# Reciprocal square roots in an adaLN block: from nine Newton instructions on VectorE to an estimate exp(-0.5 ln x) on ScalarE and one Newton step, with the clamp folded into the scaling and a new order of the two rows

## The chip, the cores and the metric

One Trainium2 chip, all 8 cores, each with its own two of the 16 batch rows; the cores exchange nothing. The metric is the device time of the slowest core in microseconds (us), as the median of several executions. A profile shows one execution. Engines in it: PE (TensorE matmuls), PEld (its weight loads), DVE (VectorE), ACT (ScalarE), POOL (GpSimd), SP (SyncE, which issues the DMAs).

## What is computed

Per row of the batch, with x of 512 x 128 (float32 throughout):

```python
sa, ca, ga, sb, cb, gb = modulation(silu(c) @ Wmod)          # ga, gb kept away from zero
h = layernorm(x) * (1 + ca) + sa
x = x + ga * attn(h)         # 16 heads of 64, 8 segments of 64 positions, softmax in a segment
                             # and a running memory over the earlier ones
h = layernorm(x) * (1 + cb) + sb
x = x + gb * ffn(h)

# ffn: two layers of
q, k, v = split(shift(x) @ wqkv)                             # 8 heads of 64
q = q / clip(norm(q), 1e-12) * qs ; k = k / clip(norm(k), 1e-12) * ks   # then rotary factors
x = x + local_attention(q, k, v) @ wo                        # window of 64 and the one before
h = layernorm(shift(x)) * lg + lb
a, g = split(h @ w1 + b1) ; x = x + (a * gelu(g)) @ w2 + b2
```

`layernorm` divides by sqrt(variance + 1e-5). Reciprocal square roots are needed in both places: of 4 variances per partition for each layer norm (4 of these per row), and of 16 squared lengths per partition for q and k of each tile of 128 positions (2 layers x 4 tiles per row).

## The kernel before

Each core works on rows b = 0 and b = 1. A row goes through a stage "A" (layer norm, the first attention) and then a stage "F" (the two ffn layers). Within F a layer runs over four tiles t of 128 positions. A tile is projected (PE, line L689), copied from PSUM and squared by ACT (`f_project`, copies at L1266, squares at L1379), multiplied with the rotary tables by POOL (`f_rotate` on POOL, L1536 and L1539) and summed there for q (L467). DVE sums the squares (L1054), forms the reciprocal roots (`f_lengths`), adds the two halves of k (`f_rotate` on DVE, L467) and scales q and k (`f_scale`, L1088). PE transposes them (L699) and forms scores (L715). DVE masks them and takes the maxima (L1101, L1105), ACT takes the exponentials (L1417), and PE reads the values with them (L726, L739, L748). At the end of a layer come the output projection (L757), a layer norm (`f_statistics`), the hidden layer (L778 on PE, Gelu at L1437 on ACT, L1144 on DVE) and the projection down (L786).

The reciprocal root is all on DVE. `rsqrt(b, n, call)` starts from the integer estimate (L872, `-0.5 * bits + 0x5F3759DF`) and takes three Newton steps of three instructions (L878 square, L882 times -0.5 x, L887 the new estimate). Each of the ten waits on a semaphore for the one before it. For lengths a clamp to 1e-24 comes first (L1060), and the two half sums of k are put between the Newton steps 1 and 2 (`beside`). For a layer norm a memset and an addition of epsilon come first (L897, L902), and after it the four normalising instructions (L907).

Every engine runs its instructions in the order in which they were written. That order is written out by hand: each engine has a generator `row(b)` with the steps of one row, and `in_turns(TURNS, row)` merges the two by a string in which the k-th digit says whose next step comes. There is such a string for SP, PE, DVE, ACT and POOL (786 digits for DVE, 404 for ACT). In the order of before row 0 runs ahead in stage A: when DVE starts the statistics of row 0 for the second layer norm, row 1 still has its last segment of stage A in front of it.

POOL clears the buffers of F for a row (`f_clear`, L1521 to L1524) as soon as the last part of stage A of this row has been added to X. It waits for the same event as DVE's layer norm there (`f_norm`).

The functions that ACT uses are Copy, Relu, Square, Exp and Gelu. Loads of its function table are no part of the source: they are put in when the program is built, and stand in the trace as ACT_TABLE_LOAD with the line of the ACTIVATE behind them.

Of the kernel before, what the change touches and what calls it, by code (L numbers as in the profile page):

```python
# [22 lines left out]
I32 = mybir.dt.int32  # L23
ALU = mybir.AluOpType
ACT = mybir.ActivationFunctionType
# [30 lines left out]
RSQRT_MAGIC = float(0x5F3759DF)  # L56
RSQRT_OPS = 10
# [89 lines left out]
def f_order():  # L147
# [22 lines left out]
    "01001101010010110101")  # L170
PE_TURNS = (
    "0100001111000000001100011000111000001000111000010110001011000110001110011111001111000101000111100011"
    "1000001100111001110111000111000110001110001100111000110001111000110000011100110011100011000110001111"
    "1011110011000111010000111000011010111101111111101001010001110011010010001100100011101010010100111001"
    "1100011100111001101010010110110100010101010111011110000000100010011111100100110101010100010100011111"
    "10001010010110011111110001001111001100110101010101001001011011010110100000010111111011")
DVE_TURNS = (
    "0100000000100000000001001010010010001111110111100111000011110111011000010000000100000111110100010000"
    "0111111111111111110111111001100000000000010000010000101111000000001011111111110111111100000011111011"
    "1010000100010010000000111100100010000111111111111110110000000000101011010111100000010101010111111111"  # L180
    "1111000000000111101011100001011010101010110000000000011001111101011101111101010101011010010010000000"
    "0001111011011111111111101001001010101010000000000000101010111111101011111010111110101100111100110000"
    "0010100000001010001111111111101011100000000110000100000111010101010101010000000111101010101100000001"
    "1111111111011001100010101010111010010010000000011111111111111110101111110000001010000000000101101110"
    "10101010101111111111101010101100110011001100000000000000110111111011111101101001110111")
ACT_TURNS = (
    "0100000000110000101000001111000000111100111110100011100001110000011011100010111101001111100111100010"
    "1010000000101100001011111000011111000010111110111100010000101101000011100010111110001111101111011110"
    "0001000000111001111001011000001100011111101100010000110011010111110110001100101111000010101111110000"
    "0000010110000011111010100010001101100111111110010000010100111111100111011000101110101010000111011100"  # L190
    "0111")
POOL_TURNS = (
    "01001001011000010011111100001001110110001001110110010010110011100101100111000000111101100101110011")


def adaln_block(nc, x, wq, wkv, wout, betas, wqkv, qsc, ksc, wo, lng, lnb, w1, b1, w2, b2, c, wmod,
                ident_d, sel_e_d, mask_d, rot_d, out):
    with ExitStack() as ctx:
# [33 lines left out]
        betg = sb("betg", [P, HH // ZQ, DK])  # L232

# [71 lines left out]
        bn, mv, var, rs, rt = small("bn", NT, 6), small("mv", NT, 2), small("var", 16), small("rs", 16), small("rt", 16)  # L305
        smax, fmax, recO = small("smax", 8), small("fmax", 2, 4), small("recO", 4)
# [18 lines left out]
        s_bn, s_var, s_rs = signal("s_bn"), signal("s_var"), signal("s_rs")  # L325
# [538 lines left out]
        def _(dve):  # L864
            v = nc.vector

            def rsqrt(b, n, call, beside=lambda j: ()):

                s, k = s_rs, call * RSQRT_OPS
                yield  # L870
                dve.wait_ge(*s_var.of(b, call + 1))
                v.tensor_scalar(rs[b][:, 0:n].bitcast(I32), var[b][:, 0:n].bitcast(I32), -0.5, RSQRT_MAGIC,  # L872
                                ALU.mult, ALU.add).then_inc(s[b], 1)
                yield from beside(0)
                for i in range(3):
                    yield
                    dve.wait_ge(*s.of(b, k + 3 * i + 1))
                    v.tensor_tensor(rt[b][:, 0:n], rs[b][:, 0:n], rs[b][:, 0:n], ALU.mult).then_inc(s[b], 1)  # L878
                    yield from beside(3 * i + 1)
                    yield  # L880
                    dve.wait_ge(*s.of(b, k + 3 * i + 2))
                    v.scalar_tensor_tensor(out=rt[b][:, 0:n], in0=rt[b][:, 0:n], scalar=-0.5, in1=var[b][:, 0:n],  # L882
                                           op0=ALU.mult, op1=ALU.mult).then_inc(s[b], 1)
                    yield from beside(3 * i + 2)
                    yield
                    dve.wait_ge(*s.of(b, k + 3 * i + 3))
                    v.scalar_tensor_tensor(out=rs[b][:, 0:n], in0=rt[b][:, 0:n], scalar=1.5, in1=rs[b][:, 0:n],  # L887
                                           op0=ALU.add, op1=ALU.mult).then_inc(s[b], 1)
                    yield from beside(3 * i + 3)
# [148 lines left out]
            def shift(b, l, k):  # L1038
# [9 lines left out]
            def f_lengths(b, l, t):  # L1048

                for w in range(2):  # L1050
                    i = 2 * (l * NT + t) + w
# [575 lines left out]
```

## Time and profile before

| | |
|---|---|
| median of 3 runs | 525.38 us (524.66 to 530.3) |
| the profiled execution | span 516.4 us on the slowest core, 513.7 to 516.4 over the 8 cores |
| busy on the slowest core | PE 402.3 us (78%), PEld 284.9 (55%), DVE 396.5 (77%), ACT 294.0 (57%), POOL 188.8 (37%) |
| mean granted clock of TensorE | 0.925 to 0.938 of full speed over the 8 cores |
| instructions | 10029, of them 1011 on DVE and 665 on ACT |
| ACT_TABLE_LOAD | 4 of 1283 ns each |

The span is 9.0 us below the median of the runs: it leaves out what lies around the first and the last instruction. Times inside the trace count from the start of the span. Stage A of row 0 ends at about 216 us and that of row 1 at about 239 us. Layer 0 of F has its tiles between about 252 and 350 us, layer 1 between about 388 and 478 us, and the ends of the two layers lie at 350 to 388 and 478 to 516.4 us. A busy share is a mean over such stretches, so a table by stretch says more than the sum. An instruction on DVE that stands in the trace with a long time may have waited within it.

### The profile page before, as it was taken

To read this page: it belongs to the slowest core of one execution; us is meant where nothing else is said; L and a number is where in the kernel's file an instruction comes from. 1 tells how busy PE (TensorE), PEld (TensorE's weight loads), DVE (VectorE), ACT (ScalarE), POOL (GpSimd) and SP (SyncE) were. 2 spreads that over 40 slices of the span, in tenths; PEclk is the share of its full clock that TensorE was granted. 3 is DMA by queue.
4 is the path that set the end of the run, shared out by engine and by line. 5 is a ranking of instruction groups with operands and counts; after the bars stand their busy time and mean duration, and the time that the engine had idled before them with its cause. 6 is when DMAs were issued, how large, how long until landed. Compare 5 with 4: busy or idle time off the path is not lost.

```text
span 516.4 us, 10029 instructions; the slowest of 8 cores (513.7 to 516.4 us)
## 1 busy us (share of the span) xinstructions
PE 402.3 (78%) x3572; PEld 284.9 (55%) x3572; DVE 396.5 (77%) x1011; ACT 294.0 (57%) x665; POOL 188.8 (37%) x175
## 2 busy tenths in 40 slices
PE   2797989899889988746376877788878597678885
PEld 2686878688777776633134445553333444465432
DVE  5848687766377767987879999964877799996673
ACT  1296896766687767404257956752328585567221
POOL 8011231733141515448396563000339664420000
PEclk9998999999899999968597998998989798789999
DMA  7770000000000000000001100000010100000001
GB/s 199 219 208 2 1 1 2 2 3 1 1 2 2 1 2 1 2 2 21 21 21 43 32 2 12 1 2 0 12 31 22 43 21 12 12 1 1 2 0 41
DMA packets 9872, 12.94 MB, mean 25 GB/s; under 512 B 2912, under 2 KB 6624, under 8 KB 9696
## 3 DMA queue, kind: packets, MB, share of 16 engines
q1 hardware_dynamic: 9824, 12.30, 9.1%
q8 instruction: 29, 0.48, 0.4%
q14 instruction: 19, 0.16, 0.1%
HBM read 8.05 MB, written 0.52 MB: 17 GB/s over the span
## 4 chain that ended last, share of the span: by engine, by line
DVE 29%; PE 18%; issue 7%; ACT 4%; POOL 1%; DVEq 0%; POOLq 0%; ACTq 0%
DVE rs L872 3%; PE bank L757 3%; DVE rt L878 3%; PE bank L689 3%; PE bank L778 3%; DVE rowmem L1101 3%; DVE rs L887 2%; DVE var L1054 2%; DVE rt L882 2%; DVE rowmem L467 2%; ACT WKV L1417 2%; PE bank L786 2%; PE bank L715 1%; DVE fmax L1105 1%; ACT rowmem L1266 1%
## 5 line engine op out<-in xcount | busy, mean ns | idle before, releaser
L1266 ACT ACTIVATE rowmem<-bank 64x256 f32<-64x256 f32 (+2 forms) x334 | 158.5, 487 | 101.9 <-PE bank L650 29.5
L1536 POOL TENSOR_TENSOR rowmem<-rowmem,ROT 128x512 f32<-128x512 f32 x32 | 41.1, 1285 | 76.9 <-ACT rowmem L1266 76.9
L1514 POOL TENSOR_TENSOR rowmem<-rowmem 128x256 f32<-128x256 f32 x28 | 22.6, 823 | 97.5 <-DVE rowmem L1010 97.5
L1502 POOL TENSOR_TENSOR rowmem<-rowmem,KEEP 128x1040 f32<-128x1040 f32 x16 | 38.2, 2396 | 50.8 <-ACT rowmem L1266 35.6
L689 PE MATMUL bank<-WQKV,rowmem 128*128 128x512 f32 x96 | 51.2, 660 | 5.5 <-DVE rowmem L1046 5.5
L1417 ACT ACTIVATE WKV<-rowmem,fmax 128x128 f32<-128x128 f32 x128 | 40.7, 392 | 20.8 <-DVE fmax L1105 20.7
L599 PE MATMUL bank<-rowmem 128*64 128x130 f32 x480 | 35.1, 286 | 11.6 <-DVE rowmem L995 5.6
L715 PE MATMUL bank<-rowmem 128*64 128x256 f32 x256 | 35.9, 410 | 8.2 <-issue 4.6
L1539 POOL TENSOR_TENSOR rowmem<-rowmem,ROT 128x512 f32<-128x512 f32 x32 | 40.7, 1273 | 0.0
L467 POOL TENSOR_TENSOR WQ<-rowmem 128x256 f32<-128x256 f32 x32 | 23.6, 759 | 40.4 <-PE bank L699 40.1
L599 PEld LDWEIGHTS bank<-rowmem 128*64 128x64 f32 x480 | 26.7, 139 | 17.7 <-DVE rowmem L995 7.1
L995 DVE TENSOR_TENSOR rowmem<-bank,rowmem 64x256 f32<-64x256 f32 x56 | 23.6, 422 | 15.9 <-ACT rowmem L1266 15.3
L521 PE MATMUL bank<-rowmem,WKV 128*128 128x128 f32 x256 | 33.5, 285 | 0.3
L521 PEld LDWEIGHTS bank<-rowmem,WKV 128*128 128x128 f32 x256 | 30.9, 197 | 2.6 <-issue 1.4
L689 PEld LDWEIGHTS bank<-WQKV,rowmem 128*128 128x128 f32 x96 | 17.6, 204 | 25.0 <-issue 20.2
L715 PEld LDWEIGHTS bank<-rowmem 128*64 128x64 f32 x256 | 18.1, 143 | 22.4 <-issue 17.8
L726 PE MATMUL bank<-ID,WKV 128*128 128x128 f32 x128 | 22.8, 308 | 9.7 <-ACT WKV L1417 7.8
L1054 DVE TENSOR_REDUCE var<-rowmem 128x8 f32<-128x512 f32 x32 | 20.8, 677 | 9.8 <-ACT rowmem L1379 9.8
L1266 ACT ACTIVATE WKV<-bank 128x512 f32<-128x512 f32 x32 | 18.9, 593 | 16.6 <-PE bank L726 16.6
L739 PEld LDWEIGHTS bank<-rowmem,WKV 128*64 128x64 f32 x512 | 20.7, 154 | 13.3 <-ACT WKV L1266 9.1
L739 PE MATMUL bank<-rowmem,WKV 128*64 128x65 f32 x512 | 24.1, 243 | 4.6 <-ACT WKV L1266 4.6
L1101 DVE TENSOR_TENSOR rowmem<-MASK,bank 128x512 f32<-128x512 f32 x32 | 21.7, 679 | 6.6 <-PE bank L715 6.4
(127 smaller groups left out, 882.6 us busy)
## 6 DMA issues: line engine op xcount, KB each, us to landing
rowmem<-rowmem SPq DMA_DIRECT2D x28, 130.0 KB, 2.3
WQKV<-in_wqkv SPq DMA_DIRECT2D x1, 1536.0 KB, 8.9
WKV<-in_wkv SPq DMA_DIRECT2D x1, 1024.0 KB, 11.7
ROT<-in_rot_d SPq DMA_DIRECT2D x2, 512.0 KB, 10.3
W<-in_w SPq DMA_DIRECT2D x1, 682.0 KB, 6.8
X<-in_x SPq DMA_DIRECT2D x2, 256.0 KB, 5.1
WQ<-in_wq SPq DMA_DIRECT2D x1, 512.0 KB, 8.5
WOUT<-in_wout SPq DMA_DIRECT2D x1, 512.0 KB, 4.3
```

The source lines that it names most:

```text
L467: return tensor_tensor(normed[b][w][:, :, mine], qka[b][:, w, :, mine], qkb[b][:, w, :, other], ALU.add)
L521: last = mm(a_bank(b, "kv", g, k)[:, cl * cols:(cl + 1) * cols], WKV[:, KVC * k + cl, :], hT[b][:, g * NPG:(g + 1) * NPG, :, :].rearrange( ...
L599: last = mm(a_bank(b, name, n, k)[half_rows(p2), jl * VW:(jl + 1) * VW], weights[:, hh, :], values[:, hh, :], start=True, stop=True)
L689: mm(f_bank(b, *name)[:, :], hsT[b][:, t * P:(t + 1) * P], WQKV[:, l, w * INNER:(w + 1) * INNER], start=True, stop=True).then_inc(f_ready[ ...
L715: last = mm(f_bank(b, "S", l, i, k)[half_rows(wp), hl * 256:(hl + 1) * 256], FQT[b][:, hp, w * WIN:(w + 1) * WIN], FKD[b][:, hp, :, w * WI ...
L739: last = mm(f_bank(b, "O", l, i, k)[half_rows(wp), hp * (DH + 1):(hp + 1) * (DH + 1)], PTf[b][:, hp, wp * 64:wp * 64 + 64], v[:, i, 4 * k ...
L1101: v.tensor_tensor(Sm[s % 2][b], mask, f_bank(b, "S", l, i, k)[:, :].rearrange("p (a t) -> p a t", a=4), ALU.subtract)\
L1266: return f(o, i, ACT.Copy)
L1417: last = f(Pf[b][:, h, :], Sm[s % 2][b][:, h, :], ACT.Exp, scale=-1.0, bias=fmax[b][:, s % 2, h:h + 1])
L1502: g_.tensor_tensor(VG[b][:, :, :], VD[b][:, m * HH:(m + 1) * HH, :], KEEP[:, :, :], ALU.mult).then_inc(s_vg[b], 1)
L1536: g_.tensor_tensor(qka[b][:, w, :, :], qk[b][:, w, :, :], ROT[:, l, 2 * w, t, :].unsqueeze(1).broadcast_to([P, LH, DH]), ALU.mult)\
L1539: g_.tensor_tensor(qkb[b][:, w, :, :], qk[b][:, w, :, :], ROT[:, l, 2 * w + 1, t, :].unsqueeze(1).broadcast_to([P, LH, DH]), ALU.mult)\
```

## The change

1. `rsqrt` on DVE has three instructions instead of ten: `rt = (x + least) * ra`, `rt = rt * -0.5 * ra`, `rs = (rt + 1.5) * ra`, where `ra` is an estimate that ACT delivers. All three are SCALAR_TENSOR_TENSOR.
2. ACT has a new step `seed`: `rg = Ln(x + floor)`, then `ra = Exp(-0.5 * rg)`. The bias is a pointer to one of two small constants (1e-37 for lengths, 1e-5 for variances). The Exp waits for the Ln, and from the second call on also for the last use of `ra`. There is one seed for each of the 24 reciprocal roots.
3. The clamp L1060 goes. The scaling (`f_scale`) becomes `min(rs, 1e12) * normed` as one SCALAR_TENSOR_TENSOR. The memset L897 and the addition L902 of the layer norms go too.
4. DVE sums the squares of a tile earlier (`f_squares`): those of tile i + 2 between the two reads of tile i. The two half sums of k stand ahead of the Newton step.
5. An Ln on one element with an unused result stands at the start of ACT's program, ahead of the first Exp, and another (`log_table`) straight behind the last Gelu of each layer of each row.
6. All five strings of turns are new, with 610 digits for DVE and 426 for ACT. The two rows now stay within a few steps of each other through the whole program. Written out, ACT's order has the seeds of the two rows mostly next to each other or a few steps apart, and at the end of layer 0 it is: seed of row 0, seed of row 1, Gelu 0 and 1 of row 0, Gelu 0 and 1 of row 1, Gelu 2 of row 1 with its Ln, Gelu 2 of row 0 with its Ln. At the end of layer 1 the two last Gelus with their Ln also stand one behind the other.

```diff
-            def rsqrt(b, n, call, beside=lambda j: ()):
...
+            def rsqrt(b, n, call, x, least):
+
+                k = call * RSQRT_OPS
+                yield
+                dve.wait_ge(*s_seed.of(b, call + 1))
+                v.scalar_tensor_tensor(out=rt[b][:, 0:n], in0=x, scalar=least, in1=ra[b][:, 0:n],
+                                       op0=ALU.add, op1=ALU.mult).then_inc(s_rs[b], 1)
+                yield
+                dve.wait_ge(*s_rs.of(b, k + 1))
+                v.scalar_tensor_tensor(out=rt[b][:, 0:n], in0=rt[b][:, 0:n], scalar=-0.5, in1=ra[b][:, 0:n],
+                                       op0=ALU.mult, op1=ALU.mult).then_inc(s_rs[b], 1)
+                yield
+                dve.wait_ge(*s_rs.of(b, k + 2))
+                v.scalar_tensor_tensor(out=rs[b][:, 0:n], in0=rt[b][:, 0:n], scalar=1.5, in1=ra[b][:, 0:n],
+                                       op0=ALU.add, op1=ALU.mult).then_inc(s_rs[b], 1)
...
-                    v.tensor_tensor(normed[b][w], normed[b][w],
-                                    rs[b][:, w * LH:(w + 1) * LH].unsqueeze(2).broadcast_to([P, LH, DH]),
-                                    ALU.mult).then_inc(s_qkn[b], 1)
+                    v.scalar_tensor_tensor(out=normed[b][w], scalar=NORM_CLIP, in1=normed[b][w],
+                                           in0=rs[b][:, w * LH:(w + 1) * LH].unsqueeze(2).broadcast_to([P, LH, DH]),
+                                           op0=ALU.min, op1=ALU.mult).then_inc(s_qkn[b], 1)
...
+            def seed(b, n, call, x, least):
+
+                f(rg[b][:, 0:n], x, ACT.Ln, bias=floor[:, least:least + 1]).then_inc(s_ln[b], 1)
+                act.wait_ge(*s_ln.of(b, call + 1))
+                if call:
+
+                    act.wait_ge(*s_rs.of(b, RSQRT_OPS * call))
+                f(ra[b][:, 0:n], rg[b][:, 0:n], ACT.Exp, scale=-0.5).then_inc(s_seed[b], 1)
+
+            def layer_seed(b, call, rs_call):
+                yield
+                act.wait_ge(*s_bn.of(b, 8 * call + 2 * NT))
+                seed(b, NT, rs_call, mv[b][:, :, 1], 1)
+
+            def f_lengths(b, l, t):
+                yield
+                act.wait_ge(*s_ss.of(b, 2 * (l * NT + t) + 2))
+                seed(b, 2 * LH, l * (NT + 1) + 2 + t, var[b][:, 0:2 * LH], 0)
+
+            def log_table(b, l):
+
+                if l:
+                    act.wait_ge(*s_warm.of(b, l))
+                f(warm[:, b:b + 1], floor[:, 1:2], ACT.Ln).then_inc(s_warm[b], 1)
...
                 f(gel[b][0:n, k, :], f_bank(b, "g", l, k)[0:n, :], ACT.Gelu, bias=B1[0:n, l, 1, k:k + 1]).then_inc(s_gel[b], 1)
-
+                if k == len(HCH) - 1:
+                    log_table(b, l)
+
+            act.wait_ge(s_floor, B)
+            f(warm[:, B:B + 1], floor[:, 1:2], ACT.Ln)
             act.wait_ge(s_c, 16)
             f(sil[:, :], cT[:, :], ACT.Exp, scale=-1.0).then_inc(s_setup_act, 1)
+            in_turns("01" * 2, lambda b: layer_seed(b, 0, 0))
...
+                yield from layer_seed(b, 1, 1)
                 for l in range(DEPTH):
                     yield from f_project(b, l, 0)
+                    yield from f_lengths(b, l, 0)
                     yield from f_project(b, l, 1)
+                    yield from f_lengths(b, l, 1)
...
                         yield from f_open(b, l, 2 * i + 1)
+                        if i + 2 < NT:
+                            yield from f_lengths(b, l, i + 2)
                     yield from f_rows(b, l, NT - 1)
+                    yield from layer_seed(b, 2 + l, l * (NT + 1) + 2 + NT)
                     for k in range(3):
                         yield from f_hidden(b, l, k)
```

## Rows read from the trace of the kernel before

**Rows 1.** Windows by stage: stretch, length, busy us of each engine, clock, DMA.

```profile
30.00:215.00 185.00, 163.65 (x2005) 140.57 (x2005) 130.37 (x316) 133.16 (x319) 60.69 (x48) 0.98 0.03 10
215.00:252.00 37.00, 17.60 (x108) 11.01 (x103) 30.51 (x75) 10.37 (x21) 23.02 (x21) 0.76 0.07 15
252.00:350.00 98.00, 75.00 (x593) 45.78 (x592) 87.56 (x220) 61.70 (x142) 42.02 (x40) 0.92 0.07 15
350.00:388.00 38.00, 30.87 (x76) 13.49 (x76) 25.36 (x65) 12.05 (x20) 9.35 (x9) 0.91 0.06 14
388.00:478.00 90.00, 69.30 (x548) 45.50 (x548) 78.36 (x181) 60.33 (x139) 42.76 (x40) 0.89 0.07 16
478.00:516.40 38.40, 29.20 (x106) 13.17 (x102) 22.68 (x74) 7.56 (x12) 0.00 (x0) 0.97 0.05 14
```

**Rows 2.** Groups of instructions on DVE: count, busy us, mean ns, idle before.

```profile
L878 DVE TENSOR_TENSOR rt<-rs 128x16 f32<-128x16 f32 (+1 forms) x72 | 25.5, 359 | 1.4
L872 DVE TENSOR_SCALAR rs<-var 128x16 int32<-128x16 int32 (+1 forms) x24 | 23.6, 1007 | 0.4
L887 DVE SCALAR_TENSOR_TENSOR rs<-rt,rs 128x16 f32<-128x16 f32 (+1 forms) x72 | 19.5, 275 | 1.1
L882 DVE SCALAR_TENSOR_TENSOR rt<-rt,var 128x16 f32<-128x16 f32 (+1 forms) x72 | 17.2, 243 | 1.1
L1060 DVE TENSOR_SCALAR var<-var 128x16 f32<-128x16 f32 x16 | 7.2, 449 | 0.2
```

**Rows 3.** Timeline of POOL and DVE from 265.9 us: start, duration in us.

```profile
265.95 1.28 POOL L1539 TENSOR_TENSOR rowmem<-rowmem,ROT 128x512 f32<-128x512 f32 x1
266.07 1.20 DVE L887 SCALAR_TENSOR_TENSOR rs<-rt,rs 128x16 f32<-128x16 f32 x1
```

**Rows 4.** Timeline of POOL and DVE around row 1's second layer norm.

```profile
239.27 3.93 POOL L1524 MEMSET rowmem<- 128x4608 f32 x1
239.92 0.14 DVE L887 SCALAR_TENSOR_TENSOR rs<-rt,rs 128x16 f32<-128x16 f32 x1
240.23 7.88 DVE L872 TENSOR_SCALAR rs<-var 128x4 int32<-128x4 int32 x1
...
249.72 0.16 DVE L887 SCALAR_TENSOR_TENSOR rs<-rt,rs 128x4 f32<-128x4 f32 x1
```

**Rows 5.** Sums over 252:350 and 388:478, for tile rt and for line L872.

```profile
sum 188.00, DVE 45.17; mean DVE 22.58
sum 188.00, DVE 9.28; mean DVE 4.64
```

**Rows 6.** Instructions of single lines: ns min/median/max, first and last start.

```profile
L1088 DVE TENSOR_TENSOR WQ<-WQ,rs x16: 679/692/1733, 255.7 to 464.9; 128x512 f32<-128x512 f32 x16
L965 DVE SCALAR_TENSOR_TENSOR rowmem<-rowmem x16: 681/690/2878, 41.3 to 215.2; 128x512 f32<-128x512 f32 x16
```

**Rows 7.** Timeline of ACT around two table loads; in brackets its idle time.

```profile
358.53 1.28 ACT L1437 ACT_TABLE_LOAD   x1 [8.13 <-PE bank L778]
359.83 1.26 ACT L1437 ACTIVATE rowmem<-bank,B 128x512 f32<-128x512 f32 x2
...
486.10 1.28 ACT L1437 ACT_TABLE_LOAD   x1
493.62 0.69 ACT L1437 ACTIVATE rowmem<-bank,B 128x512 f32<-128x512 f32 x1 [6.23 <-PE bank L778]
```

**Rows 8.** Groups of instructions on ACT: the first Exp and the softmax exponentials.

```profile
L1440 ACT ACTIVATE sil<-cT 128x2 f32<-128x2 f32 x1 | 0.2, 203 | 0.5 <-DMA cT<-in_c 0.5
L1417 ACT ACTIVATE WKV<-rowmem,fmax 128x128 f32<-128x128 f32 x128 | 40.7, 392 | 20.8 <-DVE fmax L1105 20.7
```

**Rows 9.** Timeline of DVE in the first layer norm.

```profile
9.89 0.70 DVE L872 TENSOR_SCALAR rs<-var 128x4 int32<-128x4 int32 x2
...
12.38 2.14 DVE L907 TENSOR_SCALAR rowmem<-X,mv,rs 128x128 f32<-128x128 f32 x8
```

**Rows 10.** What TensorE waited for from 0 to 32 us: total, times, longest.

```profile
PE bank L507 <- DVE rowmem L919: 3.3, 1, 3.3
```

More of the change, by code:

```diff
@@ L55 @@
 FAR = 1.0e30
-RSQRT_MAGIC = float(0x5F3759DF)
-RSQRT_OPS = 10
+RSQRT_OPS = 3
+NORM_MIN = 1e-37
+NORM_CLIP = 1e12
 def half_rows(half):
@@ new lines @@
+    "0110110101111111000100110001001101110011001101010011011011001011011001010100000000111101010110010011"
+    "0010101100100110010000110101101010001011011110101101001110110010110011010100100010100101110010011010"
+    "0100110011011101010010011001011101010001010101011010100001011111101011010101001000000001101101011011"
+    "10011010011011110011101010100010101100110010010101100101010101010101010110110000110101")
+DVE_TURNS = (
+    "0100110001101100001000100001011101010100100101001101111011011000011001101101000101001010100100100111"
+    "1111111011110101011110000010100111101001101101110110101010110110100100000001000000001010111111010101"
+    "0001011001001000100010010011001011111111011000000010011111111100010111010101001110101011010100101011"
+    "0011100010101001101000010100110101110010111001110010101010000010101101011100110001011001100010111011"
+    "0011001100001101100000001101111110110110110010010001110100000111000011001100000100001001111111111110"
+    "0001111110001101010110111110000100110011001010101011001010001110001100110101001100110010010011110110"
+    "0101001101")
@@ L305, in adaln_block @@
         bn, mv, var, rs, rt = small("bn", NT, 6), small("mv", NT, 2), small("var", 16), small("rs", 16), small("rt", 16)
+        ra, rg = small("ra", 16), small("rg", 16)
         smax, fmax, recO = small("smax", 8), small("fmax", 2, 4), small("recO", 4)
@@ L1054, in f_lengths @@
                     v.tensor_reduce(var[b][:, w * LH:(w + 1) * LH], qks[b][:, w, :, :], AX, ALU.add).then_inc(s_ss[b], 1)
-                yield
-                dve.wait_ge(*s_ss.of(b, 2 * (l * NT + t) + 2))
+            def f_lengths(b, l, t):
+                for hf in range(2):
+                    yield from f_rotate(b, l, t, 1, hf)
                 if l + t:
                     dve.wait_ge(*s_qkn.of(b, 2 * (l * NT + t)))
-                v.tensor_scalar(var[b][:, 0:2 * LH], var[b][:, 0:2 * LH], 1e-24, None, ALU.max).then_inc(s_var[b], 1)
-                def beside(j):
-                    if j in (4, 5):
-                        yield from f_rotate(b, l, t, 1, j - 4)
-                yield from rsqrt(b, 2 * LH, l * (NT + 1) + 2 + t, beside)
+                yield from rsqrt(b, 2 * LH, l * (NT + 1) + 2 + t, var[b][:, 0:2 * LH], 0.0)
             def f_rotate(b, l, t, w, hf):
@@ L1240, in row @@
                     yield from shift(b, l, 0)
+                    yield from f_squares(b, l, 0)
                     yield from f_lengths(b, l, 0)
+                    yield from f_squares(b, l, 1)
                     yield from f_scale(b, l, 0)
@@ L1249, in row @@
                         yield from f_read(b, l, 2 * i)
+                        if i + 2 < NT:
+                            yield from f_squares(b, l, i + 2)
                         yield from f_read(b, l, 2 * i + 1)
```

66 lines of the change are left out of this document (17 added, 49 removed).

## The prediction

> **What bounds the kernel now.** I read the table of windows first, since the shares of the whole span hide two different kernels [rows 1]. In stage A (30 to 215 us) TensorE is busy 163.65 of 185 us, 88%, and DVE 70%: TensorE bounds it. Over the tiles of F (252 to 350 and 388 to 478 us, 188 us together) DVE is busy 87.56 + 78.36 = 165.9 us, also 88%, TensorE 144.3 us (77%) and ACT 122.0 us (65%). DVE bounds those. At the two ends of layers (350 to 388, 478 to 516.4) nothing is full: a chain of matmuls, Gelus and small steps runs through them, row behind row.
>
> The groups on DVE say what fills it [rows 2]: the roots alone take 25.5 + 23.6 + 19.5 + 17.2 + 7.2 = 93.0 us for 256 instructions on at most 16 elements per partition. The means of 243 to 1007 ns are not work. Such an instruction took 0.14 us at 239.92 us [rows 4], while another of the same line took 1.20 us, from 266.07 to 267.27 [rows 3], which is when POOL's multiplication (265.95, 1.28 us) ended. So much of these 93 us is DVE standing behind POOL. One integer estimate stood for 7.88 us behind a clear of 3.93 us and the multiplications after it [rows 4].
>
> **What is removed on DVE.** In the 188 us of tiles the lines that touch rt take 45.17 us and L872 takes 9.28 us [rows 5]. L1060 adds 14 of its 16, 14/16 x 7.2 = 6.3 us [rows 2]. Together 60.8 us. In their place come three instructions for each of some 15 lengths, 45. Their price is bounded by 0.14 us, unhindered [rows 4], and 1.20 us, each behind POOL [rows 3]. I take 0.30, a little over the means of the same forms, 0.243 and 0.275 [rows 2], since fewer of them now stand between other work: 13.5 us (6 to 54). DVE falls from 165.9 to about 118.6 us, 63% of these stretches. It stops being the bound.
>
> The min in the scaling costs nothing: a SCALAR_TENSOR_TENSOR of 128x512 has a median of 690 ns where the old TENSOR_TENSOR had 692 [rows 6]. The two half sums of k and the sums of squares are the same instructions elsewhere. If DVE now waits for POOL at the half sums, ahead of the root, it does so instead of between the Newton steps. I count 0.
>
> **What is added on ACT.** No Ln stands in the trace. An ACTIVATE of 128x2 took 203 ns, one of 128x128 with a bias pointer 392 ns [rows 8]. I take 0.30 us for the Ln (16 elements, a pointer) and 0.20 for the Exp: 0.5 us a seed, bounds 0.4 and 0.8.
>
> The larger question is the table. The loads of before take 1.28 us each and stand ahead of a function that the loaded table lacks; two of the four are shown [rows 7]. The change names functions, not tables. A placement that looks at the function at hand brings in front of an Ln a table that has Ln, which need not have Exp. The Exp of the same seed then needs its own load, and the next Ln another. I take this case as the likeliest, on judgement: no row shows a placement that looked further than the function it stood in front of, and none shows an Ln. Its price follows from the written order. At the start three Ln and three Exp alternate: 6 loads. The second layer norm has 4, the tiles of layer 0 have 8 seeds and 16, those of layer 1 have 15 (its first seed finds Ln loaded by `log_table`). Each end of a layer has 8: two seeds, then Gelu, Ln, Gelu, Ln. That makes 57 in place of 4.
>
> In the 188 us of tiles lie 16 seeds of 2 x 1.283 + 0.5 = 3.07 us, so 49 us. ACT goes from 122.0 to about 170 us (one load there falls away). At the share that the busiest engine had so far, 88% [rows 1], this takes 170 / 0.88 = 193 us, which is +5. But a seed with its loads holds ACT for 3 us, and two rows' seeds for 6, while copies and exponentials of both rows stand behind it, for which TensorE waits. At 80% it would be 212 us, +24, at 95% 179 us, -9. I take 200 us: **+12**.
>
> A row shows what a switch costs: load at 358.53, the ACTIVATE behind it at 359.83, 1.30 us [rows 7]. The Trainium skill, page "ScalarE: Activation LUTs", section "What ACT_TABLE_LOAD costs", counts about 2.66 us for every switch, a drain of 1.38 us included. By that the 57 loads would be 152 us of ACT instead of 73. The row has no such gap behind the load, and I go by the row.
>
> **The start.** The layer norm of both rows there is a chain on the path: TensorE waits 3.3 us for the modulation that follows it [rows 10]. Before, the estimates start at 9.89 and the normalising at 12.38 us [rows 9]. After, from about 9.7: Ln, load, Exp, load, Ln, load, Exp (the first load of Ln goes ahead of its wait, as the one at 486.10 did, which ended long before its Gelu at 493.62 [rows 7]) = 2 x 0.5 + 3 x 1.28 = 4.8 us, then 0.6 for three instructions of the second row, to 15.1 us: **+2.7**.
>
> **Stage A.** No instruction changes, only the order: 0. TensorE could lose or gain some four points of its 88%: 163.65 / 0.92 = 178 and / 0.84 = 195 against 185, so -7 to +10.
>
> **From A to F (215 to 252).** The root of row 1's layer norm takes from 240.23 until about 249.9: 7.88 us and nine steps of 0.2 (last start 249.72) [rows 4], 9.7 us. After, Exp with its load, and a second seed in front of it, then three steps: about 5.5 us. The clear of 3.93 us stays and can still hold another instruction. **-4** (-7 to +2).
>
> **The two ends of layers.** A chain of eleven steps of 0.2 us, 2.2, becomes 0.5 + 1.3 + 0.6 = 2.4 for the first row and some 3 more for the second, which in the new order is right behind it. Between the last two Gelus of a layer come Ln with its load and a load back, 2 x 1.28 + 0.3 = 2.9 us. TensorE's matmuls of the other row cover part of both. I take 2.5 of these 6 us an end: **+5** (0 to +12). The cover is TensorE's work for the other row; if it is gone the whole 6 us show.
>
> **The sum.** 2.7 + 0 + 12 - 4 + 5 = +15.7 on a span of 516.4: 532. This execution lies 9.0 us below the median of the runs (525.38), so **541 us**, +3.0%.
>
> **Rivals.**
> *One table serves both.* The Ln at the start brings a table with both functions, and only the Gelus and the Ln behind them cost loads: 1 + 2 x 4 = 9. A rule for it is in the Trainium skill, page "ScalarE: Activation LUTs", section "Table sets: the hidden batching unit": a set named `natural_log_exp_and_others` holds both, and "ln(x) then exp(x)" costs one load. No row here confirms or refutes it. Then ACT gains only 8 us over the tiles and TensorE, at 144.3 us, is the fullest. At the 88% of stage A this is 144.3 / 0.885 = 163 us, -25; I take -22, as the rows still wait for each other. Start -1, A to F -7, ends +2 (only the Ln and loads among the Gelus stay). Sum -28: 516.4 - 28 + 9 = **497 us**. This is the case on the other side, and it decides wherever an Ln and an Exp need no load between them.
> *The loads come, but ACT carries them.* ACT's 65% [rows 1] speaks for it, and that the sums of squares now come a tile ahead. It needs ACT at 95% over the tiles, 21 us less than in my sum: **520 us**. Against it: no engine in any stretch of rows 1 is over 90%.
> *The new order hurts stage A.* With both rows at the same place, DVE and ACT are wanted by both at once. TensorE at 84% gives +10 on top: **551 us**.
>
> **Chances and range.** My forecast 0.58 (own range 523 to 562), one table 0.25, loads carried 0.10, stage A hurt 0.07. About 1% is what can be told from no change here. Faster by over 1% (below 520.1): 0.25 and half of 0.10, 0.30. Within 1%: 0.12, from the lower edge of the forecast and the other half. Slower: 0.58. The range leaves out the lower half of "one table" and what lies above 562: 500 to 562.
>
> **What would show it.** ACT_TABLE_LOAD in the page of after: 57, or 9. DVE's busy time: down by about 70 us in all, with three groups of 72 small instructions in place of the ones in rows 2. ACT's busy time over the tiles near 170 us with loads, near 130 without. The first matmul of stage A at 18.3 + 2.7 us, or 1 us earlier than before. If the loads are 9, my choice of the table was wrong and nothing else need be. If they are 57 and the time is still below 520, my allowance for what stands behind a seed was. If TensorE's busy share in stage A has moved by over four points, the order did it.

## The result, and the profile of the kernel after

| | before | after |
|---|---|---|
| median of the runs | 526.13 us (4 runs beside it) | 552.24 us (4 runs, 551.09 to 552.87) |
| the profiled execution, slowest core | span 516.4 us | span 551.1 us |
| spans of the 8 cores | 513.7 to 516.4 us | 545.0 to 551.1 us |
| mean granted clock of TensorE | 0.925 to 0.938 | 0.819 to 0.832 |

The ratio is 1.0505, with a 95% interval from 1.039 to 1.0621. The kernel became slower by 5%. I forecast slower, by 3%, at 541 us. Medians are over all executions, ratios and their intervals only over those in which neither die (four cores) was held to a lower clock than the other, so a ratio can differ from the quotient of two medians.

The last row of the table says that two things are mixed in this number. In the profiled execution all eight cores had a low granted clock. The same kernel, run again beside before (below), gave a ratio of 1.031, with cores at 0.92. I take the two apart further down.

From the page of after: the busy time of each engine, and the chain that ended last.

```profile
span 551.1 us, 9954 instructions; the slowest of 8 cores (545.0 to 551.1 us)
PE 438.4 (80%) x3572; PEld 313.5 (57%) x3572; DVE 321.6 (58%) x811; ACT 372.7 (68%) x771; POOL 187.8 (34%) x175
...
PE 51%; ACT 25%; DVE 12%; issue 11%; DMA 1%; SPq 0%; ACTq 0%; DVEq 0%
```

DVE lost 75 us (396.5 to 321.6), ACT gained 79 (294.0 to 372.7). PE shows 36 us more for the same 3572 matmuls.

Groups of instructions on ACT in after, in the columns of [rows 2]:

```profile
L1364 ACT ACT_TABLE_LOAD x24 | 30.8, 1283 | 0.4
L1359 ACT ACT_TABLE_LOAD x23 | 29.5, 1283 | 0.4
L1453 ACT ACT_TABLE_LOAD x4 | 5.1, 1283 | 0.1
L1380 ACT ACT_TABLE_LOAD x4 | 5.1, 1283 | 0.1
L1458 ACT ACT_TABLE_LOAD x1 | 1.3, 1283 | 0.7 <-PEq L1648 0.7
L1460 ACT ACT_TABLE_LOAD x1 | 1.3, 1283 | 0.0
L1364 ACT ACTIVATE ra<-rg 128x16 f32<-128x16 f32 (+1 forms) x24 | 5.1, 212 | 0.3
L1359 ACT ACTIVATE rg<-var,floor 128x16 f32<-128x16 f32 x16 | 4.9, 308 | 0.6 <-DVE var L1045 0.4
```

24 + 23 + 4 + 4 + 1 + 1 = 57 loads, 73 us. Every Exp of a seed (L1364) has its own, and every Ln (L1359) but one: 47 loads at the seeds. The Ln and the Exp themselves take 0.31 and 0.21 us.

Groups on DVE in after that answer to [rows 2] and to the scaling in [rows 6]:

```profile
L1075 DVE SCALAR_TENSOR_TENSOR rowmem<-rs,rowmem 128x512 f32<-128x512 f32 x16 | 11.7, 748 | 0.0
L1075 DVE SCALAR_TENSOR_TENSOR WQ<-rs,WQ 128x512 f32<-128x512 f32 x16 | 11.1, 702 | 0.2
L879 DVE SCALAR_TENSOR_TENSOR rt<-rt,ra 128x16 f32<-128x16 f32 (+1 forms) x24 | 5.6, 250 | 0.2
L875 DVE SCALAR_TENSOR_TENSOR rt<-var,ra 128x16 f32<-128x16 f32 x16 | 4.7, 301 | 0.0
L883 DVE SCALAR_TENSOR_TENSOR rs<-rt,ra 128x16 f32<-128x16 f32 (+1 forms) x24 | 3.7, 167 | 0.2
...
L1088 DVE TENSOR_TENSOR rowmem<-MASK,bank 128x512 f32<-128x512 f32 x32 | 21.9, 686 | 52.3 <-PE bank L718 45.8 <-issue 6.5
```

The roots take 14 us where they took 93. The mask addition (L1088 here, L1101 before) now stands idle 52.3 us in all, nearly always for the scores of TensorE. DVE now has time to spare.

Windows of after, with the stretches shifted to its own stages, beside [rows 1]:

```profile
30.00:215.00 185.00, 168.70 (x1815) 148.02 (x1815) 115.69 (x280) 127.32 (x306) 54.38 (x42) 0.83 0.04 11
250.00:350.00 100.00, 76.05 (x462) 45.50 (x461) 56.62 (x128) 79.95 (x157) 51.26 (x48) 0.71 0.09 20
350.00:400.00 50.00, 45.56 (x206) 22.97 (x205) 26.05 (x70) 27.05 (x49) 0.00 (x0) 0.81 0.00 0
400.00:500.00 100.00, 71.35 (x501) 44.35 (x500) 60.91 (x129) 83.70 (x168) 51.08 (x48) 0.84 0.09 20
```

Over the tiles ACT is at 80 and 84% and DVE at 57 and 61%: the bound has moved as forecast. In stage A TensorE was granted 0.83 of its full 2.4 GHz, where before had 0.98 [rows 1]. It wasn't a mixture of full speed and half of it: each of the twenty windows of 2 us between 100 and 140 us shows 0.81. TensorE was busy 91% of the stretch with fewer matmuls (1815 to 2005).

### The profile page after: what moved, and what is told of

The parts are those of the page before. It is cut to its first block, busy times and chain, and to the rows that moved or that the text cites. A ratio compares the mean times of both kernels' runs of the same rounds, so it can differ in the third digit from the quotient of the medians.

```text
span 551.1 us, 9954 instructions; the slowest of 8 cores (545.0 to 551.1 us)
## 1 busy us (share of the span) xinstructions
PE 438.4 (80%) x3572; PEld 313.5 (57%) x3572; DVE 321.6 (58%) x811; ACT 372.7 (68%) x771; POOL 187.8 (34%) x175
## 4 chain that ended last, share of the span: by engine, by line
PE 51%; ACT 25%; DVE 12%; issue 11%; DMA 1%; SPq 0%; ACTq 0%; DVEq 0%
ACT rowmem L1257 8%; PE bank L718 6%; PE bank L524 6%; PE bank L692 5%; PE bank L602 4%; PE bank L781 4%; ACT L1364 4%; ACT L1359 3%; PE bank L510 3%; PE bank L662 3%; PE bank L789 2%; ACT WKV L1433 2%; PE bank L760 2%; PE bank L642 2%; DVE rowmem L986 2%
## 5 line engine op out<-in xcount | busy, mean ns | idle before, releaser
L718 PE MATMUL bank<-rowmem 128*64 128x256 f32 x256 | 45.4, 513 | 20.4 <-issue 20.1
L692 PE MATMUL bank<-WQKV,rowmem 128*128 128x512 f32 x96 | 53.2, 703 | 1.0 <-DVE rowmem L1037 1.0
L1088 DVE TENSOR_TENSOR rowmem<-MASK,bank 128x512 f32<-128x512 f32 x32 | 21.9, 686 | 52.3 <-PE bank L718 45.8
L718 PEld LDWEIGHTS bank<-rowmem 128*64 128x64 f32 x256 | 24.7, 180 | 38.4 <-issue 34.3
L602 PE MATMUL bank<-rowmem 128*64 128x130 f32 x480 | 38.4, 304 | 5.2 <-DVE rowmem L986 2.4
L602 PEld LDWEIGHTS bank<-rowmem 128*64 128x64 f32 x480 | 29.8, 150 | 11.2 <-DVE rowmem L986 4.6
L524 PE MATMUL bank<-rowmem,WKV 128*128 128x128 f32 x256 | 35.7, 305 | 0.5 <-ACT rowmem L1257 0.5
L692 PEld LDWEIGHTS bank<-WQKV,rowmem 128*128 128x128 f32 x96 | 20.4, 225 | 27.4 <-issue 26.6
L524 PEld LDWEIGHTS bank<-rowmem,WKV 128*128 128x128 f32 x256 | 34.3, 219 | 1.4 <-ACT rowmem L1257 1.0
L479 DVE COPY rowmem<-bank 128x512 f32<-128x512 f32 x16 | 11.1, 692 | 39.4 <-PE bank L662 26.5
L742 PE MATMUL bank<-rowmem,WKV 128*64 128x65 f32 x512 | 22.5, 239 | 12.5 <-ACT WKV L1257 12.3
L1364 ACT ACT_TABLE_LOAD x24 | 30.8, 1283 | 0.4
L742 PEld LDWEIGHTS bank<-rowmem,WKV 128*64 128x64 f32 x512 | 18.8, 148 | 20.5 <-ACT WKV L1257 17.1
L1359 ACT ACT_TABLE_LOAD x23 | 29.5, 1283 | 0.4
```

What stands on the lines that cost most here:

```text
L524: last = mm(a_bank(b, "kv", g, k)[:, cl * cols:(cl + 1) * cols], WKV[:, KVC * k + cl, :], hT[b][:, g * NPG:(g + 1) * NPG, :, :].rearrange( ...
L602: last = mm(a_bank(b, name, n, k)[half_rows(p2), jl * VW:(jl + 1) * VW], weights[:, hh, :], values[:, hh, :], start=True, stop=True)
L692: mm(f_bank(b, *name)[:, :], hsT[b][:, t * P:(t + 1) * P], WQKV[:, l, w * INNER:(w + 1) * INNER], start=True, stop=True).then_inc(f_ready[ ...
L718: last = mm(f_bank(b, "S", l, i, k)[half_rows(wp), hl * 256:(hl + 1) * 256], FQT[b][:, hp, w * WIN:(w + 1) * WIN], FKD[b][:, hp, :, w * WI ...
L742: last = mm(f_bank(b, "O", l, i, k)[half_rows(wp), hp * (DH + 1):(hp + 1) * (DH + 1)], PTf[b][:, hp, wp * 64:wp * 64 + 64], v[:, i, 4 * k ...
L1359: f(rg[b][:, 0:n], x, ACT.Ln, bias=floor[:, least:least + 1]).then_inc(s_ln[b], 1)
```

## The experiments

The theory: 48 of the 57 loads (the 47 at the seeds and that of the first Exp, L1460) go if Ln and Exp share a set, and they alone turn the arithmetic from a gain into a loss. Rivals: the new order of the rows does it; a load costs more than the time for which it holds ACT; or the low clock comes with the kernel. "Before" always ran beside the experiment, on the same chip.

**The same kernel again.** No edit.

> The changed kernel itself once more, on the chip of the runs before. In the recorded profile all eight cores showed a granted clock of 0.83 from 30 to 215 us, while the runs with the same order of rows and one table or the old roots showed 0.98 there on undisturbed cores. If the low clock came with that chip or those executions and not with the kernel, undisturbed cores show 0.98 here and the time is 520 to 535 us (the run with one table, 490.5, and 25 to 45 us of loads). If the loads lower the clock, it is 0.83 again and the time 540 us or more.

Measured: 538.88 us median of 8 runs, ratio 1.031 (1.0292 to 1.0329). In its profiled execution six cores had a clock of 0.91 to 0.93 and spans of 524.0 to 526.9 us, two had 0.885 and 0.888 and 531.6 and 530.8 us. Core 3, over stage A and the two layers' tiles:

```profile
30.00:215.00 185.00, 160.09 (x1986) 137.68 (x1987) 126.58 (x319) 133.11 (x320) 62.80 (x48) 0.99 0.04 12
250.00:345.00 95.00, 67.18 (x574) 43.91 (x572) 58.45 (x131) 82.24 (x171) 42.32 (x39) 0.89 0.08 18
385.00:480.00 95.00, 64.31 (x545) 43.49 (x544) 59.97 (x128) 81.04 (x168) 42.17 (x40) 0.86 0.07 17
```

With the same instructions in the same order stage A is granted 0.99 here and 0.83 there (0.98 or 0.99 on all eight cores here). So the low clock isn't fixed by this kernel. The four executions behind the ratio took 532.84 to 535.04 us, at the upper edge of the 520 to 535 expected for a clock that isn't held down, and the median of all eight lies above it. Over these windows of the tiles ACT is busy 163.3 of 190 us, 86%.

**One set for both functions.** After, with the set that holds Ln and Exp loaded by hand:

```diff
+            nc.scalar.preload_act_table_set("natural_log_exp_and_others")
             f(warm[:, B:B + 1], floor[:, 1:2], ACT.Ln)
...
+                nc.scalar.preload_act_table_set("natural_log_exp_and_others")
                 f(warm[:, b:b + 1], floor[:, 1:2], ACT.Ln).then_inc(s_warm[b], 1)
```

> The changed kernel, with one thing different: ScalarE is told by hand to load the table that holds both Ln and Exp at the start and behind the last Gelu of each layer and row, so that only 9 loads are left of 57. Theory L (the loads): they stand for some 39 us of the chain that ended last (4% + 3% of 551 us) and hold up more behind them; the time falls by 40 us or more, to 500 to 512 us, below the kernel before. Theory O (the new order of the rows, with the granted clock of 0.81 in stage A): the loads were mostly hidden and the time stays above 540 us. Under both, if the clock of stage A comes from the order, it stays at 0.81 here.

Measured: 490.49 us, ratio 0.9431 (0.936 to 0.9502). All loads of its profile, in the groups of ACT:

```profile
L1454 ACT ACT_TABLE_LOAD x4 | 5.1, 1283 | 0.3 <-PE bank L781 0.2
L1380 ACT ACT_TABLE_LOAD x4 | 5.1, 1283 | 0.1
L1459 ACT ACT_TABLE_LOAD x1 | 1.3, 1283 | 0.9 <-DVE floor L1164 0.9
```

Nine, and 48 fewer turn a loss of 3.1% into a gain of 5.7%. Nothing else was touched. The time lies below the 500 to 512 us expected, which were counted from the 551 us of the recorded execution. On cores with a clock over 0.9 the span falls from a median of 525.1 us (six cores of the repeated run) to 486.2, by 39 us.

**The order and the arithmetic apart.** Three kernels: after's arithmetic in the old order of the rows (55 loads), the same with one set, and the old roots in the new order. Each takes its five strings from the other kernel, with the added or missing steps put beside their neighbours:

```diff
-    "0100110001101100001000100001011101010100100101001101111011011000011001101101000101001010100100100111"
+    "0100000000100000000001001010010010001111110111100111000011110111011000010000000100000111110100010000"
```

> The changed kernel with its loads, but with the two rows merged as in the kernel before (its strings for SP, PE and POOL; for DVE and ACT every step at the place of the step it replaces). Theory L: the loads weigh as much in this order, 540 to 556 us. Theory O: back to 520 to 530 us. If the order sets the clock of stage A, it is back at 0.95 or more between 30 and 215 us.

> Both at once: one table for Ln and Exp, and the rows merged as before. It is the change in its arithmetic alone. Theory L: 495 to 508 us, at most 8 us from the run with one table in the new order. Theory O: far below the run with one table in the new order, by 25 us or more.

> The kernel before with its ten instructions per root on VectorE and no Ln, but with the rows merged as in the changed kernel (its strings for SP, PE and POOL; the Newton steps spread over the places of the three). The order alone. Theory L: within 10 us of the kernel before, 520 to 536 us. Theory O: 545 us or more. The clock of stage A: 0.81 if the order lowers it, 0.98 if the estimate on ScalarE does.

| | old roots | new, loads at the seeds | new, one set |
|---|---|---|---|
| old order | 1 | 1.0202 (1.0128 to 1.0277) | 0.9699 (0.9626 to 0.9773) |
| new order | 1.0064 (1.0027 to 1.01) | 1.031 (1.0292 to 1.0329) | 0.9431 (0.936 to 0.9502) |

The order costs 0.6% with the old roots and about 1% with the loads. Only without the loads does it pay: 0.9431 is 2.8% below 0.9699. In either order the loads decide the sign.

Two of the three missed what was expected of them. The arithmetic with its loads in the old order came to a median of 531.61 us, just above the 520 to 530 of the rival and below the 540 to 556 of the theory, which were again counted from 551; the ratio, 1.0202, lies clear of 1 and speaks for the theory. With one set the new order gained 0.0268 of 519 us, 14 us, on the old one, where at most 8 was expected.

**The loads in the kernel before.** An idle Ln and Exp on one element behind each of the 16 projections:

```diff
+                f(idle[:, 0:1], one[:, :], ACT.Ln).then_inc(s_i1, 1)
+                f(idle[:, 1:2], one[:, :], ACT.Exp).then_inc(s_i2, 1)
```

> The kernel before, with an Ln and an Exp on one element behind the last copy of each of the 16 projections, results unused: 36 loads instead of 4, no new wait of VectorE and nothing else changed. It prices loads where VectorE is the bound. If an engine at 65% carries them: within 4 us of the kernel before. If each pair holds up what stands behind it in ScalarE's queue: 10 to 30 us slower (16 pairs of 3 us are 47 us).

Measured: ratio 1.03 (1.0268 to 1.0332), 15.5 us on the 518 us of before beside it, one microsecond for each pair. ACT was at 65% over these tiles [rows 1]. That a free third of an engine doesn't hide 32 loads is what speaks against my rival "ACT carries them".

**Fewer loads still.** One set, and the Ln behind the last Gelu only once (4 loads):

```diff
-                if k == len(HCH) - 1:
+                if k == len(HCH) - 1 and l == 0 and b == 0:
```

> The run with one table, and the Ln behind the last Gelu kept only for row 0 in layer 0, so that no load stands between the two last Gelus of a layer: 4 loads. By my term for the ends of layers (2.9 us of loads between the Gelus, of which some 40% show) it gains 1 to 3 us an end on the run with one table: 485 to 489 us. If TensorE covers them there, no difference.

Measured: ratio 0.9415 (0.9384 to 0.9446), a span of 484.4 us to 488.1. The intervals overlap. By the spans five loads at the ends are worth up to 4 us.

**Time alone, without loads.** One set, and two copies of 128x512 in place of each of the 48 seed loads:

```diff
+            def hold():
+                for _ in range(2):
...
+                    f(held[:, :], full[:, :], ACT.Copy).then_inc(s_held, 1)
```

> The run with one table, with two copies of 128x512 (some 0.6 us each) on ScalarE in place of each of the 48 loads of the seeds, at the same places in its queue. If a load costs what 1.28 us of any work on ScalarE cost, the time is that of the changed kernel in the same state, within 6 us. If a switch of tables also drains or holds the engine, the copies cost clearly less, by 10 us or more.

Measured: 524.41 us, ratio 1.0126 (1.0106 to 1.0146). So copies alone bring back 0.07 of 519 us, 36 us. By the medians of the spans on cores over 0.9 it is 520.7 - 486.2 = 34.5, and the loads take 4.4 more (525.1). That is within the 6 us at which a load costs what any such work costs. The ratios are further apart, 1.0126 and 1.031, or 9.5 us, since in every execution with loads some core had a lower clock. One seed in each, first with loads (the repeated kernel), then with copies:

```profile
310.26 1.28 ACT L1359 ACT_TABLE_LOAD   x1
311.56 0.31 ACT L1359 ACTIVATE rg<-var,floor 128x16 f32<-128x16 f32 x1
311.88 1.28 ACT L1364 ACT_TABLE_LOAD   x1
313.18 0.21 ACT L1364 ACTIVATE ra<-rg 128x16 f32<-128x16 f32 x1
```

```profile
309.20 1.33 ACT L1369 ACTIVATE held<-full 128x512 f32<-128x512 f32 x2
310.44 0.29 ACT L1374 ACTIVATE rg<-var,floor 128x16 f32<-128x16 f32 x1
310.76 1.29 ACT L1369 ACTIVATE held<-full 128x512 f32<-128x512 f32 x2
311.96 0.20 ACT L1380 ACTIVATE ra<-rg 128x16 f32<-128x16 f32 x1
```

From the first line to the end of the Exp it is 3.13 us with loads and 2.96 with copies, although load and pair of copies are equally long: ACTIVATEs overlap their neighbours (1.33 from 309.20 ends at 310.53, and the Ln starts at 310.44), the load doesn't. Nearly all that the loads cost, 34.5 of 38.9 us, is the time for which ACT is held.

**Copies only at the lengths.** The same, without the copies at the eight seeds of layer norms.

> The kernel with one set and the two copies of 128x512 in place of a load, as in the run with copies at all 24 seeds, but only at the 16 seeds of lengths: nothing at the eight seeds of the layer norms. With copies everywhere the ratio was 1.0126, without any 0.9431, so all 48 pairs cost 0.0695 of about 519 us, 36 us. My terms for the loads that go with one set were +12 and +22 in the tiles (34), 3.7 at the start, some 3 from A to F and 3 at the ends (44 in all): by that 0.78 of the 36, 28 us, return here, a ratio of about 0.997 (0.985 to 1.005). The rival: the layer norms, where nothing stands beside the chain, carry as much as the tiles. Their eight seeds hold 2 x 1.3 us each, 21 us if all of it is on the path, leaving 15 for the tiles: a ratio of about 0.972 (0.96 to 0.98).

Measured: ratio 1.0223 (1.0092 to 1.0354), but with six cores at 0.81 to 0.84. So it ran once more, beside the kernel with one set:

> The same kernel as the run with copies at the 16 seeds of lengths, whose cores had a granted clock of 0.81 to 0.87 in nearly all executions, so that its ratio (1.0223, from 1.0092 to 1.0354) says little of the copies. Two cores of one execution, at 0.916, had spans of 515.3 and 516.0 us, where the kernel with copies at all seeds had 519.5 to 522.5 at the same clock and the kernel with one set 482.6 to 488.1. By those two cores the tiles carry some 31 of 36 us. My theory expects a ratio of 0.985 to 1.005 where the clock is undisturbed, the rival (half in the layer norms) 0.96 to 0.98.

> The kernel with one set for Ln and Exp once more, beside the copies at the 16 seeds of lengths on the same chip. My theory: some 28 us under that kernel (22 to 33), and 0.935 to 0.950 of the kernel before. The rival: some 15 us under it.

Measured: 537.32 us (ratio 1.0138, 1.0106 to 1.0171) and 510.23 us (0.9631, 0.9598 to 0.9665). Both ratios missed what I expected (0.985 to 1.005 and 0.935 to 0.950); both kernels were granted 0.82 to 0.86 on most cores here. Their difference, 27.1 us, is the one expected (28; the rival: 15). Two cores of the first at 0.916 had 514.0 and 515.2 us, 28.4 over the 486.2 of one set. So the tiles carry about three quarters of the price.

**POOL shortened.** Before, with the rotary multiplications on one head of eight, from the second tile on:

```diff
+                    nh = LH if l + t == 0 else 1
...
-                    g_.tensor_tensor(qka[b][:, w, :, :], qk[b][:, w, :, :],
+                    g_.tensor_tensor(qka[b][:, w, 0:nh, :], qk[b][:, w, 0:nh, :],
```

> The kernel before with POOL's rotary multiplications (L1536, L1539) cut to the first of eight heads on all tiles but each row's first. It leaves out seven eighths of the rotary products there and tells only of times. My reading of the long small instructions on VectorE was that they stand behind POOL: then L878 (359 ns), L887 (275) and L882 (243) fall to 0.15 to 0.19 us, and only the integer estimate keeps the one of 7.9 us behind the clear of the buffers. VectorE loses some 30 to 40 us of busy time, and since it was the fullest engine over the tiles the time falls by 15 to 35 us: ratio 0.93 to 0.97. The rival: these lengths belong to the instructions themselves (a fixed cost or their own waits): the means stay within 10% of those of before and the time falls by under 1%. TensorE's matmuls are the same in number.

The groups of its DVE, core 0, beside [rows 2]:

```profile
L872 DVE TENSOR_SCALAR rs<-var 128x16 int32<-128x16 int32 (+1 forms) x24 | 15.9, 673 | 0.4
L882 DVE SCALAR_TENSOR_TENSOR rt<-rt,var 128x16 f32<-128x16 f32 (+1 forms) x72 | 14.0, 199 | 1.1
L887 DVE SCALAR_TENSOR_TENSOR rs<-rt,rs 128x16 f32<-128x16 f32 (+1 forms) x72 | 13.4, 190 | 1.1
L878 DVE TENSOR_TENSOR rt<-rs 128x16 f32<-128x16 f32 (+1 forms) x72 | 12.9, 183 | 1.4
```

The same instructions take 183, 190 and 199 ns instead of 359, 275 and 243. Six of its cores, at 0.96, had spans of 477.4 to 478.8 us against 513.7 to 516.4. That is 37 us, a little over the 15 to 35 expected. Over all executions the median was 498.16 us beside 528.94, a ratio of 0.942. Its results are wrong, as products are left out. Whether some of the 37 us is POOL's own part of the chain this run doesn't tell. The small instructions of before were indeed standing behind POOL.

## Why the prediction was right, and where it wasn't

A core with a clock over 0.9 shows the kernel with little of the low clock in it. On such cores I took the first and last start of the softmax exponentials in each layer. Core 7 of before, core 3 of the repeated after, core 0 with one set:

```profile
L1417 ACT ACTIVATE WKV<-rowmem,fmax x64: 385/389/419, 265.4 to 345.8; 128x128 f32<-128x128 f32 x64
L1417 ACT ACTIVATE WKV<-rowmem,fmax x64: 385/388/412, 395.4 to 477.7; 128x128 f32<-128x128 f32 x64
```

```profile
L1433 ACT ACTIVATE WKV<-rowmem,fmax x64: 384/390/438, 269.7 to 339.1; 128x128 f32<-128x128 f32 x64
L1433 ACT ACTIVATE WKV<-rowmem,fmax x64: 384/392/434, 401.6 to 478.2; 128x128 f32<-128x128 f32 x64
```

```profile
L1434 ACT ACTIVATE WKV<-rowmem,fmax x64: 385/390/443, 263.7 to 321.0; 128x128 f32<-128x128 f32 x64
L1434 ACT ACTIVATE WKV<-rowmem,fmax x64: 384/392/436, 381.1 to 443.9; 128x128 f32<-128x128 f32 x64
```

The same rows of other kernels fill this table (core 4 for old roots and for copies at the lengths, core 1 for copies at all seeds and for one set in the old order, core 0 for the loads in the old order). Tiles are the sum of both layers' exponentials, ends what lies between and behind them.

| us | up to the first | tiles | ends | span |
|---|---|---|---|---|
| before | 265.4 | 162.7 | 88.3 | 516.4 |
| old roots, new order | 267.9 | 144.1 | 108.1 | 520.1 |
| after | 269.7 | 146.0 | 108.3 | 524.0 |
| one set, new order | 263.7 | 120.1 | 104.3 | 488.1 |
| one set, copies at all seeds | 269.5 | 143.7 | 107.6 | 520.8 |
| one set, copies at the lengths | 266.0 | 144.1 | 103.9 | 514.0 |
| after's arithmetic, old order | 260.9 | 165.4 | 97.6 | 523.9 |
| one set, old order | 251.4 | 160.2 | 89.5 | 501.1 |

One core stands here for eight, and the choice matters by a few us: core 3 of after has the shortest span of its six cores over 0.9, core 7 of before and core 0 of one set have the longest of theirs. The medians of the cores over 0.9 are 515.1 us for before, 520.7 for old roots in the new order, 525.1 for after and 486.2 for one set.

- **57 loads, one for each Exp of a seed and each Ln but one**: right to the last one. The choice that the price hung on, that the placement looks at the function at hand, is what the trace shows. The Trainium skill, page "ScalarE: Activation LUTs", section "Table sets: the hidden batching unit", has Ln and then Exp in one load. The run with one set agrees with it where the set is asked for by name; the trace of after, which names none, has two loads a seed.
- **DVE stops being the bound**: right. Its busy time fell by 75 us (forecast about 70), over the tiles to 118.4 of 190 us, 62% (63%). The min in the scaling costs nothing that shows: the medians are 684 ns for L1075 into WQ and 683 into rowmem, beside 692 for WQ before [rows 6].
- **ACT over the tiles**: 163.3 of 190 us, 86%, where I had 170 of 200, 85%. ACT's work was sized right. Its share depends on the windows, and the length that I drew from it was wrong, as the next points show.
- **The rival "one table serves both"** was worked out at -28 us on the span. The run gave 516.4 - 488.1 = 28.3, and 0.9431 against 497 / 525.38 = 0.946. That the sum fits is luck: I had the tiles at -22, the ends at +2 and what lies ahead at -8. By the table they are -42.6, +16.0 and -1.7.
- **The price of the loads was too high.** In my terms they cost 15.7 + 28 = 43.7 us. By the table it is 524.0 - 488.1 = 35.9 (38.9 by the medians): 6.0 up to the first exponential (my start and A to F: 6.7), 4.0 at the ends (3), and 25.9 in the tiles, where I had 12 + 22 = 34.
- **The tile term is the step that failed.** I set ACT's 170 us at 85% and so got stretches of 200 us, +12 on those of before. By the table after's tiles are 16.7 us shorter than those of before, 146.0 to 162.7. The ends took +20.0 instead of my +5, and what lies ahead of the first exponential +4.3 instead of -1.3. The three misses, -28.7, +15.0 and +5.6, cancel down to -8.1. What made the tiles short and the ends long is the new order, which I had put at nothing: against the old roots in the new order, after's tiles are 1.9 us longer and its ends 0.2. The comparison with my terms is a rough one, since the table counts from exponential to exponential (162.7 us of tiles before) and I counted whole stretches (188 us).
- **The order was not 0.** By the second row of the table it shortens the tiles by 18.6 us and lengthens the ends by 19.8, in all +3.7 us (+5.6 by the medians). Stage A itself came out earlier: its last addition to X starts at 227.2 (core 3 of the repeated run), and at 224.2 with the old roots in the new order (core 4), where it started at 237.9. I had looked for its effect in TensorE's share of stage A, which is 87% in the repeated run and 88% before. It lay in what no longer overlaps, as the timeline of TensorE at the end of layer 0 shows. In before:

```profile
368.32 1.98 PE L689 MATMUL bank<-WQKV,rowmem 128*128 128x512 f32 x4 [1.90 <-DVE rowmem L1046]
...
372.30 4.45 PE L778 MATMUL bank<-rowmem,W 128*128 128x512 f32 x10
...
380.79 3.24 PE L689 MATMUL bank<-WQKV,rowmem 128*128 128x512 f32 x4
383.82 3.12 PE L786 MATMUL bank<-rowmem,W 128*128 128x512 f32 x6
```

  One row is projected for layer 1 (L689) while the other still has its hidden layer and its projection down. In the repeated after, core 3, the last projections down come together, and layer 1 starts behind both:

```profile
368.16 2.85 PE L789 MATMUL bank<-rowmem,W 128*128 128x512 f32 x6
371.60 2.85 PE L789 MATMUL bank<-rowmem,W 128*128 128x512 f32 x6 [0.59 <-DVE rowmem L1131]
374.28 3.98 PE L692 MATMUL bank<-WQKV,rowmem 128*128 128x512 f32 x8
```

- **The start** (recorded execution of after): DVE began to normalise at 13.76 us instead of 12.38, +1.4 (forecast +2.7). The two seeds take 4.9 us, as worked out (4.8), but the first Ln starts at 8.31, not 9.7: it waits only for the variances of its own row.
- **From A to F**: row 1's roots, 9.7 us before [rows 4], take from 231.36 (its Ln) to 233.76 us, 2.4 us (core 3 of the repeated run). They begin later by the seed of row 0: DVE stands idle 2.45 us for it with row 0's first step (229.96), and row 1's statistics are behind that step.
- **The clock was no term at all.** On cores over 0.9 the change is 524.0 - 516.4 = +7.6 us (+10.0 by the medians), half to two thirds of my +15.7 and between my forecast and the rival "ACT carries them" (-5.3 on the span). The median of the repeated runs has +3.1%, since in each of its 8 executions at least one core had a clock of 0.90 or less; the recorded runs have +5%, with most cores at 0.82 to 0.86. My 541 us lies between the two by luck: the loads were dearer in it than they are, and TensorE's clock, which I left out, made up for that and more.

What of the clock belongs to the kernel stays open in part. Neither the loads at the seeds nor the new order are needed for it: stage A was granted 0.82 to 0.84 on all eight cores of one execution with one set, 0.83 and 0.84 on two cores with the old roots in the new order (the line below is core 0, the view shows TensorE alone), and 0.84 on two cores of before with POOL shortened. Before, too, had cores at 0.85, with spans of about 528 us.

```profile
30.00:215.00 185.00, 167.93 (x1824) 0.83 0.04 12
```

The kernel with one set had all cores at 0.935 or more in three of five runs on one chip, and none of seven on another (510 us instead of 490). How often it comes may still depend on the loads. On that first chip after had no execution of eight with all cores at 0.90 or more (one came to 0.899), and its arithmetic in the old order one of four, while copies in place of the loads had three of four, and the idle loads in before three of five. These are few executions, so this is a hint and not shown.

The kernel with one set beats both: 0.9431 of before.

## What to carry to other kernels

Before a function goes to ScalarE, count the table loads that its neighbours in the written order bring, and look in the trace whether two functions that could share a set do so; if not, load the common set by hand. A load holds everything behind it on the engine: at a free third of ACT, a pair of 2.6 us still cost about 1 us of the span, and 1.5 to 1.6 us at the 24 seeds of after, whose fullest engine over the tiles is ACT. Take a sum that fits the measured time apart before you trust it: for one set the tiles were off by 21 us, and the ends and the start by as much the other way. Ask of small instructions on VectorE how long they are when GpSimd is idle, before their number is blamed.

## What was not expected of the hardware

- The same kernel was granted 0.82 to 0.84 through stage A on all cores in the recorded execution (on core 2 the last addition to X starts at 240.7 us) and 0.98 to 0.99 in the repeated one (227.2 on core 3): 13.5 us of stage A alone. Of the span it is 27 us (551.1 to 524.0), and 20 for the kernel with one set (508.3 on one chip, 488.1 on another).
- Where it falls differs from core to core. Over the tiles of layer 0 (250 to 345 us) core 0 of the repeated run was granted 0.75 and core 3 0.89:

```profile
250.00:345.00 95.00, 72.08 (x550) 47.73 (x549) 58.43 (x130) 82.08 (x169) 43.02 (x40) 0.75 0.08 18
```

  In shorter windows the difference is one of level. From 325 to 330 us, TensorE alone, first core 0, then core 3:

```profile
325.00:330.00 5.00, 4.90 (x70) 0.81 0.00 0
325.00:330.00 5.00, 4.79 (x68) 1.00 0.02 5
```

  Of the nineteen windows of 5 us from 250 to 345, core 0 has 0.81 in twelve and never more, core 3 has 1.00 in twelve.

  In the stretch before it (215 to 250 us) TensorE was busy 24 of 35 us on both, at 0.85. Core 0's exponentials of layer 0 run from 270.6 to 343.9 where those of core 3 run from 269.7 to 339.1, 3.9 us longer, so that here TensorE's clock costs time even though ACT is the fullest engine.
- No drain shows at a load: from the end of the Ln to the load behind it lies 0.01 us (311.56 + 0.31 to 311.88), and from the end of a load to the ACTIVATE behind it 0.02 us (310.26 + 1.28 to 311.56). The Trainium skill, page "ScalarE: Activation LUTs", section "What ACT_TABLE_LOAD costs", has 1283 ns for the load, which this trace shows too, and a drain of 1380 ns, which it doesn't.
- Cutting POOL's multiplications alone, which leaves out most of the rotary products, took 37 us off the span of before, more than the 28 us that the whole change brings with one set.
